# A transformer layer on 8 cores: the list schedule counts changes of TensorE's tile shape, with new step durations

**Profile.** One profiled execution on the slowest core, in us unless ns is written; L12 is line 12 of the kernel. 1 busy time (PEld: TensorE's weight loads), 2 busy tenths in 40 slices (PEclk: granted clock), 3 DMA queues, 4 the chain that ended last, 5 costly groups with the idle time before them and its releaser, 6 DMA issues.

```text
span 305.0 us, 7216 instructions; the slowest of 8 cores (300.1 to 305.0 us)
## 1 busy us (share of the span) xinstructions
PE 264.2 (87%) x2256; PEld 189.4 (62%) x2256; DVE 193.8 (64%) x343; ACT 150.5 (49%) x257; POOL 146.1 (48%) x271
## 2 busy tenths in 40 slices
PE   0492969899998988999999899999999989989990
PEld 0281536455655545845557467886586879979980
DVE  0720994867977746575847976677435566874852
ACT  3021105849457468256577147546867263352530
POOL 2730002514113247203525815669846888884675
PEclk9997557999999997599999899999999999997996
DMA  7769849863615575714453600110121211111012
GB/s 176 203 215 255 300 137 305 246 210 131 212 51 199 172 232 167 223 41 158 155 206 99 214 22 16 46 39 0 58 92 35 74 37 44 65 34 35 3 34 70
DMA packets 20373, 38.22 MB, mean 125 GB/s; under 512 B 4544, under 2 KB 10688, under 8 KB 18624
## 3 DMA queue, kind: packets, MB, share of 16 engines
q1 hardware_dynamic: 20336, 37.76, 39.6%
HBM read 24.64 MB, written 11.67 MB: 119 GB/s over the span
## 4 chain that ended last, share of the span: by engine, by line
PE 62%; DVE 9%; DMA 8%; issue 7%; ACT 5%; SPq 5%; POOL 3%; POOLq 0%; DVEq 0%; ACTq 0%
PE pair L605 60%; ACT probs L836 4%; DMA k_rows<-bounce 3%; SPq L548 3%; DMA probs<-L_attn_Wqkv 2%; DMA recips<-recip_bounce 2%; PE pair L608 2%; DVE row_max L897 1%; DVE row_max L902 1%; ACT staged_hi L814 1%; DVE x1t_lo L885 1%; DVE xt_lo L885 1%; DVE h_fulls L954 1%; POOL h_lo L1045 1%; DVE staged_lo L885 1%
## 5 line engine op out<-in xcount | busy, mean ns | idle before, releaser
L1028 POOL TENSOR_SCALAR_AFFINE_SELECT probs<-probs 128x256 f32<-128x256 f32 (+1 forms) x112 | 47.8, 440 | 120.7 <-ACT probs L836 120.1
L836 ACT ACTIVATE probs<-pair 128x1024 f32<-128x1024 f32 x80 | 77.9, 1027 | 7.2 <-PE pair L605 7.0
L605 PE MATMUL pair<-k_rows,q_rows 63*128 63x128 f32 (+3 forms) x256 | 44.1, 402 | 12.4 <-DMA k_rows<-bounce 6.5
L900 DVE TENSOR_REDUCE row_max<-pair 128x2 f32<-128x1024 f32 x32 | 39.0, 1219 | 16.0 <-PE pair L605 16.0
L902 DVE TENSOR_REDUCE row_max<-pair 128x8 f32<-128x1024 f32 x32 | 39.1, 1220 | 12.0 <-PE pair L605 12.0
L605 PE MATMUL pair<-probs,v_ones 128*32 128x128 f32 (+3 forms) x512 | 41.3, 443 | 1.5 <-DVE row_max L902 1.4
L605 PE MATMUL pair<-q_rows,k_rows 64*128 64x128 f32 (+3 forms) x256 | 37.8, 369 | 2.4 <-ACT probs L836 1.7
L1045 POOL TENSOR_TENSOR h_lo<-h_fulls,h_hi 128x256 fp32r<-128x256 f32 x48 | 34.5, 736 | 11.0 <-ACT h_hi L872 10.7
L605 PEld LDWEIGHTS pair<-k_rows,q_rows 63*128 63x128 f32 x256 | 23.9, 210 | 24.5 <-issue 21.0
L863 ACT ACTIVATE h_fulls<-pair 128x256 f32<-128x256 f32 x48 | 18.4, 382 | 31.5 <-PE pair L605 28.3
L605 PEld LDWEIGHTS pair<-q_rows,k_rows 64*128 64x128 f32 x256 | 21.4, 190 | 15.5 <-issue 12.3
(11 more groups left out here) (79 smaller groups left out, 460.4 us busy)
## 6 DMA issues: line engine op xcount, KB each, us to landing
q_rows<-bounce SPq DMA_DIRECT2D x24, 256.0 KB
k_rows<-bounce SPq DMA_DIRECT2D x24, 256.0 KB, 4.1
bounce<-staged_hi SPq DMA_DIRECT2D x16, 256.0 KB, 2.4
bounce<-staged_lo SPq DMA_DIRECT2D x16, 256.0 KB, 3.1
xt_sb<-x_turned SPq DMA_DIRECT2D x8, 256.0 KB, 3.8
attn<-pv_t SPq DMA_DIRECT2D x16, 128.0 KB
recips<-recip_bounce SPq DMA_DIRECT2D x8, 256.0 KB
x<-x SPq DMA_DIRECT2D x4, 512.0 KB, 4.5
```

The source lines that it names most:

```text
L605: return tensor.matmul(o, lhs, rhs, start=start, stop=stop, skip_group_check=True, **kw)
L836: scalar.activation(probs[g][:, tile, :, :], pair[:, :, :], ACT.Exp, scale=scale).then_inc(s_exp, 1)
L900: vector.tensor_reduce(maxima[:, MAXIMA, g, :, tile // 2, 3], pair[:, :, :], AX.X, ALU.max).then_inc(s_row_max, 1)
L1028: made = pool.affine_select(out=diagonal, in_=diagonal, compare_op=ALU.is_ge, fill=0.0, base=0, pattern=[[0, diagonal.shape[1]], [1, P]], ...
```

**Starting point.**

- time, median of 2 runs: 311.68 us (311.55 to 311.81)
- profiled execution, its own time: 306.52 us
- its span, slowest core (all cores): 305.0 us (300.1 to 305.0)
- TensorE matmul busy: 264.2 us (87%)
- VectorE, ScalarE, GpSimd busy: 193.8, 150.5, 146.1 us
- mean granted TensorE clock of that core: 0.923
- chain that ended last: TensorE share: 62%
- TensorE idle before matmuls, waiting for: the split of the first weights: 11.8 us
- ... for the gather of k_rows: 6.5 us
- ... for ScalarE exponentials, VectorE maxima (L897, L902): 3.6, 3.5 and 1.8 us

**Reference program.**

```python
def attention(x, Wqkv, Wout):                 # x: 32 x 512 x 256 f32, 16 heads of 16
    q, k, v = split(x @ Wqkv)
    logits = einsum('bihd,bjhd->bhij', q, k) * scale + slopes * (j - i)     # ALiBi
    attn = softmax(where(i >= j, logits, -inf))
    return einsum('bhij,bjhd->bihd', attn, v) @ Wout

def ffn(x, w_gate, w_up, w_down):             # hidden 768, integer weights / 127
    return (silu(x @ wg.T) * (x @ wu.T)) @ wd.T

x = layernorm(x + attention(x, Wqkv, Wout))
x = layernorm(x + ffn(x, w_gate, w_up, w_down))
```

**Patch.** Two things change in the plan, nothing in the work of a step. Nine durations of TensorE steps in TIMES are replaced (`scores` 0.55 to 0.3, `first` 0.77 to 0.65, `values` 1.85 to 1.45, `out` 1.75 to 1.42, `project` 1.63 to 1.41, `x1` 0.64 to 0.54 and `down` 2.86 to 2.82 fall, `pv` 1.02 to 1.2 and `gate_up` 0.79 to 0.94 rise). And a TensorE step whose tile shape differs from that of the TensorE step placed last gets a modelled start 0.2 us later, both when it is compared with the others and when it is placed.

```diff
-TIMES = dict(x1=0.64, project=1.63, values=1.85, first=0.77, max_row=0.11, scores=0.55, pv=1.02, out=1.75, gate_up=0.79,
-             down=2.86, split_hi=0.64, values_out=0.41, exp=0.92, pv_copy=0.44, attn_hi=0.5, tanh=0.26, h_hi=0.29,
+TIMES = dict(x1=0.54, project=1.41, values=1.45, first=0.65, max_row=0.11, scores=0.3, pv=1.2, out=1.42, gate_up=0.94,
+             down=2.82, split_hi=0.64, values_out=0.41, exp=0.92, pv_copy=0.44, attn_hi=0.5, tanh=0.26, h_hi=0.29,
...
 LATENCY = dict(pe=0.32, act=0.29, dve=0.23, pool=0.2, sp=0.98)
+SHAPES = dict(first="half rows", scores="half rows", pv="quarter columns")
+RESHAPE = 0.2
...
         self.order, self.banks, self.before = [], {}, {}
+        shape = None
         user, free_at, used = [None] * BANKS, [0.0] * BANKS, list(range(-BANKS, 0))
...
-                    start = max(start, free)
+                    start = max(start, free) + RESHAPE * (SHAPES.get(s[0], "whole") != shape)
...
             if banks:
+                shape = SHAPES.get(s[0], "whole")
                 self.banks[s] = banks
```

**Predicted.** The prediction took TensorE to bound the kernel from about 30 us on. From 311.7 us it took 8 us for fewer shape changes and added 2.5 us for waits: about 306 us, 8 in 10 between 298 and 314 us.

**After the run.** The edit cost 6.9% of the run time.

| | before | after |
|---|---|---|
| time, median | 310.55 us (10 runs, 305.91 to 312.96) | 329.65 us (11 runs, 328.34 to 332.28) |
| ratio of the times, 95% interval | | 1.069 (1.064 to 1.074) |
| profiled execution: span of the slowest core | 305.0 us | 330.2 us |
| span, mean of the 8 cores | 303.2 us | 324.5 us |
| changes of tile shape in the TensorE order of the plan | 133 | 100 |

A forecast was written before the change was run, and what follows sets the result against it.

The forecast's parts named there:

- what a change of shape costs: On TensorE, between half-row and whole-array steps: some 0.33 us for two changes of tile shape, or 0.16 us each.
- the expected saving of 7 to 9 us: TensorE time saved by 45 to 55 fewer changes of tile shape, nearly all in the stretch that TensorE bounds.
- the count: An estimated 170 changes of tile shape in the program, 27 us of TensorE time, of which 45 to 55 go.
- that should give back 2 to 3 us: Longer runs of one shape fill the four bank pairs, then wait for 1.22 us row maxima and 1.03 us exponentials.
- The strongest way to the other side: Later maxima or gathers; last batch's feed-forward more alone in the tail, TensorE waiting for normalisation: 318 us; slower by over 2% 0.14.

**Why the prediction was wrong, and where it was right.**

The prediction was 306.0 us, between 298 and 314, with a small chance of slower. The measured time is 329.65 us, 19 us above before.

**The main cause.** The change gives TensorE another order, and in that order it waits more and runs more of its work at the lower of its two clocks. Means of the 8 cores: idle time rose from 39.8 to 53.3 us, and the part of TensorE's busy time that the full clock would have saved, called clock loss here, rose from 16.1 to 30.3 us, with the granted clock at 0.50 (1.2 GHz) for longer. Against these 27.7 us stand 6.5 us of work saved at the full clock (2.4 GHz). That four other orders of the same steps cost time in the same two ways, 7 to 18 us more idle time and 6 to 22 us more clock loss than before, shows that it is the order. The clock loss hangs on what happens inside the half-row work, the steps that use the array as two halves of 64 rows. With useless matmuls added to 78 of the 160 half-row steps, 18.0 us more work at the full clock, the clock loss fell by 10.9 us and idle time by 6.3 us, and the kernel took 331.61 us, hardly longer than the changed one.

**Right in the main: what a change of shape costs, and what saving it brings.** The prediction read 0.16 us per change of tile shape from the starts of the matmuls. The plan went from 133 changes to 100, and the work at the full clock fell by 6.5 us (mean) or 7.6 us (slowest core), 0.20 to 0.23 us for each. With the penalty alone, 49 fewer changes brought 7.9 us, 0.16 us each. So about the expected saving of 7 to 9 us was there. It is not measured finely: with the new table alone there were 11 changes more and the work fell by 1.7 us. The Trainium skill, "TensorEngine Tiling (Array Packing)", Key Properties, says that changing the tiling mode drains TensorE; the 0.35 us ahead of the second pair of a whole-array step, against 0.23 us inside it, agrees before and after.

**Off, with no weight in the total: the count.** The prediction estimated 170 changes in the program, from two stretches in which it read 21 and about 12 (the trace has 21 and 10), and 45 to 55 of them gone. It was 133 and 33; with more changes gone and a lower price each than measured, the product came out near by luck.

**The step that failed: "that should give back 2 to 3 us".** The prediction's sum was the time before, less 8 us for shape changes, plus 2.5 us given back because longer runs of one shape wait for their banks to be emptied. The give-back measured 13.5 us of idle time and 14.2 us of clock loss. Two things were missed in it.

First, the order of TensorE is also the order of the chains on the other engines. Waits that appeared: for exponentials 3.6 to 6.0 us, for gathers 6.5 to 8.5 us, for GpSimd's `h_lo` 0 to 4.7 us, for its first normalisation 0 to 4.4 us. This could be worked out without the chip: replayed in Python with durations near those of the trace (0.41 us for a step of the first score pass, 0.30 us for one of the second, 0.16 us for each change of shape), the order of before ends at 292.5 us and the changed one at 301.8 us. The wait for the normalisation shows how it comes about. Before, the two `out` steps of the last batch stand side by side, and 7.6 us of feed-forward steps lie between their end and the transposes that need their result:

```profile
263.60 0.64 PE L605 MATMUL pair<-wout_hi,attn_lo 128*128 128x256 f32 x4
264.08 0.40 PE L605 MATMUL pair<-x1t_hi,wgate_t 128*128 128x256 f32 x2
...
271.64 1.04 PE L608 MATMUL pair<-ident,x 128*128 128x128 f32 x8
```

After, a `down` step stands between the two `out` steps, all of one shape, so that between these steps the penalty decides nothing. The second `out` ends behind it, 3.8 us of steps are left to cover the normalisation, and TensorE waits 3.13 us in the middle of the transposes:

```profile
283.16 0.65 PE L609 MATMUL pair<-wout_hi,attn_lo 128*128 128x256 f32 x4
283.64 0.41 PE L609 MATMUL pair<-wdown_t,h_hi 128*128 128x256 f32 x2
...
287.45 0.64 PE L609 MATMUL pair<-wout_hi,attn_lo 128*128 128x256 f32 x4
...
291.73 0.38 PE L612 MATMUL pair<-ident,x 128*128 128x128 f32 x2
295.24 0.85 PE L612 MATMUL pair<-ident,x 128*128 128x128 f32 x6 [3.13 <-POOL x L1080]
```

Second, the sum had no term for the clock. The page of before shows the clock below full in the two slices from 114 to 130 us; in the trace it fell there behind 5 us that held 3.35 us of half-row steps, 1.65 us of waits and no whole-array step. In the changed kernel it fell at 82 us behind such a run, with no wait longer than 0.9 us, and pairs of a whole-array step then stood 0.42 us apart instead of 0.23 us. The Trainium skill, "TensorE: Matmul & The Clock Gate", What's actually happening, says that the engine's recent activity decides whether it has 1.2 or 2.4 GHz. The run with filled half-row steps agrees: 54 matmuls instead of 38 between 80 and 85 us, and a clock of 1.00 instead of 0.71. It is not the length of the half-row runs that grew: 74 such steps stood third or later in a run before and 78 after. What grew is the idle time ahead of their matmuls, from 5.7 to 12.5 us between 50 and 215 us, and the clock loss there with it, from 6.9 to 18.2 us.

**The strongest way to the other side, as it was put.** It said that the order delays maxima or gathers and leaves the last feed-forward alone behind the normalisation, 318 us. Waits for gathers and the normalisation did grow, by 2.0 and 4.4 us, and are part of the 13.5 us of idle time; waits for the row maxima did not. The clock it did not have either, and the chance of a slower kernel, 0.14, was set too low.

**Not the table and not the penalty alone.** With the new table alone the kernel took 331.2 us, with the penalty alone 331.6 us. The losses don't add, since each edit replaces the whole order. Nor does it take either: with the old table, no penalty, and only SLACK moved from 0.076 to 0.034 (the weight of the longest path in the planner's choice) it took 320.3 us. Replayed with the old table's own durations, the old table's plan ends at 295.2 us with SLACK 0.076 and 0.074 and later with each of the 63 other values tried between 0.030 and 0.158, so that value fits the old table; the change kept it. But another SLACK for the new plan, 0.100, gave 331.2 us again, with 5.5 us less idle time and 8.1 us more clock loss.

**Pauses at any place are not it.** The old order with pauses added ahead of whole-array steps idled 8.8 us more and took 319.6 us in the one execution measured, with a clock loss of 15.4 us against 16.1. The idle time ahead of half-row matmuls was 4.5 us there, no more than in the old order.

**What stays open.** No run changed single decisions of the plan, so which of them cost most isn't known, nor whether some order with the penalty beats 310 us. How much of the clock loss would have gone if only the waits inside the half-row work had been taken away, without filling its steps, wasn't tried; the filled steps had fewer waits too (9.5 us instead of 12.5 between 50 and 215 us). That these waits bring the clock down is therefore argued from the traces, not shown by a run.

**What to carry to other kernels.**

A list schedule's order is one draw, and an input that is nearer to the truth doesn't make the next draw better: replay the new order with measured durations, and read its waits, not the reason for the edit. Where TensorE's clock has two levels, count three parts of its span, work at full clock, clock loss and idle time; here the work saved was about as forecast and a quarter of what the other two took. When reading an order, look first at idle time inside the half-row work: in these kernels 4 to 15 us more of it came with 6 to 20 us more clock loss, while 9 us of pauses ahead of whole-array steps came with none.

**What the runs showed of the hardware.**

- The granted clock fell to 0.50 at 82 us of the changed kernel though TensorE had not been idle for more than 0.9 us at a time: it was busy for 3.99 us from 75 to 80 us, 0.59 us from 80 to 81 us and all of the time from 81 us on, with half-row matmuls. With more matmuls in such steps the clock loss behind 50 us was 9.5 us instead of 21.8.
- Useless matmuls were nearly free in such stretches: with 18.0 us of them the kernel's median was 2 us longer, a difference that lies inside the intervals of the two.
- The cores of one program differ: in the changed kernel's profiled execution the spans run from 319.0 to 330.2 us and the clocks from 0.900 to 0.862, the longest span at the lowest clock. With one and the same order the clock falls at different places: from 112 to 130 us of the kernel before it was 1.00 on one core and 0.62 on another.
